# Three reorderings in the ramp of a two-layer attention kernel

### What is the reference?

```python
# first layer
u = gelu(cond @ W_proj + b_proj)
x = x + (u @ W_u)[:, None, :] + einsum('bnd,dc->bnc', x, W_e)
# second layer, X2 = x
Q1, K1 = X1e @ Wq1 + bq1, X1e @ Wk1 + bk1        # X1e: cond, the same in every row
Q2, K2 = X2 @ Wq2 + bq2, X2 @ Wk2 + bk2
V = concatenate([X1e, X2], -1) @ Wv + bv
A = softmax(Q2 @ K2.T * s) - alpha * softmax(Q1 @ K1.T * s)
x = x + A @ V
```

### What does the change do?

Three things are moved; no instruction is added or taken away. (1) `vector_product(u_ps, wp_in, condT)` goes into `rows_of_x1(0)`, between its products with x_l and its products with w_l. (2) `rows_of_x1(2)` goes ahead of `values(1)`. (3) `t_high(1)` goes ahead of `normalise(0)` on ScalarE and `t_low(1)` ahead of `blocks(0)` on VectorE.

```diff
@@ TensorE, rows_of_x1(i), between the group with x_l and the group with w_l
                 if i == 0:
+                    pe.wait_ge(ld["cond"], 16)
+                    pe.wait_ge(ld["wp"], 16)
+                    vector_product(u_ps, wp_in, condT).then_inc(prep_pe["u"], 1)
                     pe.wait_ge(prep_sb["wl"], 1)
@@ TensorE, the ramp
             rows_of_x1(0)
-            pe.wait_ge(ld["cond"], 16)
-            pe.wait_ge(ld["wp"], 16)
-            vector_product(u_ps, wp_in, condT).then_inc(prep_pe["u"], 1)
             pe.wait_ge(ld["wq1"], 16)
@@ TensorE, the loop
                 queries(i + 1)
+                if i == 0:
+                    rows_of_x1(2)
                 pe.wait_ge(vl_done, i + 1)
                 pe.wait_ge(bias_done, i + 1)
                 values(i + 1)
...
-                rows_of_x1(i + 2)
+                if i >= 1:
+                    rows_of_x1(i + 2)
@@ ScalarE
                 exponent(i)
                 if i == 0:
+                    t_high(1)
                     act.wait_ge(prep_sb["p1_columns"], 1)
                 normalise(i)
-                t_high(i + 1)
+                if i >= 1:
+                    t_high(i + 1)
@@ VectorE
                 denominator(i)
+                if i == 0:
+                    t_low(1)
                 blocks(i)
-                t_low(i + 1)
+                if i >= 1:
+                    t_low(i + 1)
```

### Where does the old version spend its time?

The page is one execution under the profiler, slowest core; times in us unless marked ns, Lnnn a source line. Parts: engine busy times, 40 slices in busy tenths (PEclk is TensorE's granted clock), DMA queues, the critical chain, the costliest instruction groups (busy, mean ns, idle before and its releaser), DMA issues.

```text
span 246.7 us, 5498 instructions
## 1 busy us (share of the span) xinstructions
PE 241.3 (98%) x2003; PEld 239.3 (97%) x2003; DVE 162.8 (66%) x385; ACT 155.6 (63%) x400; POOL 119.3 (48%) x102
## 2 busy tenths in 40 slices
PE   7999999999999999999999999999999999999994
PEld 6899999999999999999999999999999999999994
DVE  2266777766676677666667766676677666666664
ACT  4545566667766566677666667766666677665673
POOL 2471466555446665544566644445665444462220
PEclk9999999999999999999999999999999999999999
DMA  6900434355542554555453454553544455433204
GB/s 208 370 26 0 132 103 161 125 168 172 150 149 77 170 165 151 172 170 170 128 168 97 159 155 151 171 149 116 157 155 143 146 163 172 129 127 118 98 28 144
DMA packets 32714, 35.26 MB, mean 143 GB/s; under 512 B 4016, under 2 KB 19632, under 8 KB 32688
## 3 DMA queue, kind: packets, MB, share of 16 engines
q1 hardware_dynamic: 32256, 34.75, 44.5%
q10 hardware_dynamic: 432, 0.17, 0.3%
HBM read 18.65 MB, written 16.25 MB: 141 GB/s over the span
## 4 chain that ended last, share of the span: by engine, by line
PE 96%; DMA 1%; DVE 1%; issue 0%; DVEq 0%; SPq 0%
PE o_ps L284 37%; PE v_ps L284 19%; PE s_ps L284 19%; PE t_ps L284 18%; PE o_ps L278 1%; DMA we_in<-in_we_rows 1%; PE v_ps L407 1%; PE s_ps L278 1%; DVE w_l L636 0%; PE v_ps L362 0%; DVE x_l L629 0%; DVE w_h L626 0%; DVE o_sb L751 0%; PE t_ps L352 0%; DVE we_in L631 0%
## 5 line engine op out<-in xcount | busy, mean ns | idle before, releaser
L251 POOL TENSOR_TENSOR a_l<-a_keys,a_h 128x512 fp32r<-128x512 f32 x30 | 38.7, 1289 | 101.6 <-ACT a_h L494 101.6
L499 ACT ACTIVATE e_nat<-s_ps,exp_bias 128x256 f32<-128x256 f32 x64 | 29.8, 470 | 66.9 <-DVE exp_bias L609 66.9
L263 POOL TENSOR_TENSOR x_h<-x_col,zeros 128x512 fp32r<-128x512 f32 x31 | 40.1, 1292 | 14.2 <-DMA x_col<-in_x_columns 7.4
L595 DVE STREAM_TRANSPOSE a_blocks<-a_cut 128x512 f32<-128x512 f32 x30 | 21.3, 712 | 34.9 <-ACT a_cut L509 34.9
L265 POOL TENSOR_TENSOR x_l<-x_col,x_h 128x512 fp32r<-128x512 f32 x31 | 40.4, 1304 | 2.4
L509 ACT ACTIVATE a_cut<-e_nat,neg_alpha_p,r_den 128x256 f32<-128x256 f32 x60 | 32.8, 594 | 7.1 <-DVE r_den L613 7.1
L575 DVE SCALAR_TENSOR_TENSOR x_l<-o_ps,rT,x_h 128x256 fp32r<-128x256 f32 x64 | 28.0, 480 | 13.5 <-ACT x_h L479 13.5
L582 DVE SCALAR_TENSOR_TENSOR t_l<-t_ps,h0T,t_h 128x256 fp32r<-128x256 f32 x64 | 28.1, 480 | 2.0 <-ACT t_h L485 1.8
L479 ACT ACTIVATE x_h<-o_ps,rT 128x256 fp32r<-128x256 f32 x64 | 26.9, 472 | 3.2 <-PE o_ps L284 1.4
L485 ACT ACTIVATE t_h<-t_ps,h0T 128x256 fp32r<-128x256 f32 x64 | 26.1, 457 | 1.4 <-PE t_ps L284 1.4
L284 PE MATMUL v_ps<-wv_h,x_h 128*128 128x258 f32 x128 | 26.2, 286 | 0.2
(11 more groups left out here) (104 smaller groups left out, 516.4 us busy)
## 6 DMA issues: line engine op xcount, KB each, us to landing
x_col<-in_x_columns SPq DMA_DIRECT2D x32, 256.0 KB, 3.1
out<-o_sb SPq DMA_DIRECT2D x31, 256.0 KB, 3.4
a_dram<-a_blocks SPq DMA_DIRECT2D x30, 256.0 KB, 2.2
a_keys<-a_dram SPq DMA_DIRECT2D x120, 64.0 KB, 2.0
wv_in<-in_wv_rows SPq DMA_DIRECT2D x2, 256.0 KB, 5.9
wk2T_in<-in_wk_columns SPq DMA_DIRECT2D x1, 257.0 KB, 4.9
we_in<-in_we_rows SPq DMA_DIRECT2D x1, 256.0 KB, 3.3
wp_in<-in_wp_rows SPq DMA_DIRECT2D x1, 256.0 KB, 3.5
```

The lines of the kernel that those rows point to most:

```text
L251: nc.gpsimd.tensor_tensor(a_l[:, i % 2].rearrange("p k (s b j) -> p (k s) b j", s=ST, b=QB), keys_of(i), a_h[:, i % 2].bitcast(F32).rearra ...
L263: nc.gpsimd.tensor_tensor(x_h[:, j % 2], x_col[:, j % NX], zeros[:], ALU.add).then_inc(xh_done, 1)
L499: last = activation(e_nat[:, s, :], s_ps[:, s, :], ACT.Exp, bias=exp_bias[:, s:s + 1], accum_out=den[:, s:s + 1])
```

### What were the times without the change?

| what | us |
|---|---|
| time, median of 3 runs | 248.85 (248.45 to 253.37) |
| the profiled execution, its own time | 249.08 |
| its span | 246.7 |
| TensorE busy | 241.3 (98%) |
| VectorE busy | 162.8 (66%) |
| ScalarE busy | 155.6 (63%) |
| GpSimd busy | 119.3 (48%) |

### What happened to the run time?

The changed kernel takes 248.12 us (median of 22 runs, 247.48 to 253.07), the kernel before 248.56 us (median of 22, 248.37 to 253.37). By the medians that is 0.44 us. The prediction was 247.8 us and a gain of 1.1 us.

What follows compares the result with a forecast made beforehand. The prediction took TensorE to bound the kernel and summed three closed gaps, 0.7 + 0.28 + 0.13 = 1.1 us, taking 248.85 to 247.75. It forecast 247.8 us, range 247.2 to 248.7.

Steps and rivals of the forecast that it cites:

- TensorE bounds the ramp, so closing its gaps shortens the whole: From about 10 us TensorE is busy nearly throughout, so a gap closed in the ramp moves everything behind it earlier.
- cond's projection, 0.81 us, fits the gap ahead of the w_l group and saves 0.7 us: Ramp: run at 6.21 to 7.02 us between the x_l and w_l groups, it lets wu start 0.7 us earlier.
- one execution's gap of 0.64 us: Ramp: TensorE is free for 0.64 us between the x_l group and the w_l group, which waits for the DVE's w_l.
- The two gaps of the loop, 0.28 and 0.13 us: TensorE's waits in batch 1: values for exp_bias, 0.28 us, and scores for t_h, 0.13 us; both counted as gain.
- The later blocks of batch 0 are covered, since a_h is read only at 32.7 us: Loop: a_cut, the blocks and the store to DRAM come some 0.4 us later, but a_h(0) is read late enough.
- The chance of a wait for the moved loads: Ramp: wk2 and wq2 land by 8.8 us, so the chain rT, x1_h, h also comes 0.7 us earlier.
- The strongest case against, 249.3 us through late blocks, exp_bias and t: Loop: late blocks(0) delay exp_bias(1), t_h(2) and a_l(0), growing later gaps beyond the ramp's gain; no separate chance given.

### Why was the prediction right, and where it was too high?

The prediction was 247.8 us, from 247.2 to 248.7, and a gain of 1.1 us. The measured 248.12 us lie in that range, but the gain is 0.44 us by the medians and 0.6 by the ratio, about half of what was said. What gained is the projection of cond, which now runs on TensorE where it had waited for w_l.

**TensorE bounds the ramp, so closing its gaps shortens the whole.** Right. In the two profiles the changed kernel gained 0.65 us up to the product of wk2 and wq2 and 0.25 us more up to the scores of batch 3, and behind that TensorE kept its 7.1 us for each batch; from the first x W group to the end it was 241.54 us before and 240.67 after.

**cond's projection, 0.81 us, fits the gap ahead of the w_l group and saves 0.7 us.** Right in mechanism, and right in size at full pace: 0.65 us. It is the main cause of the measured gain: with that move alone the kernel was 0.45 us faster (ratio 0.9982, interval 0.9970 to 0.9994), and with the two loop parts alone 0.15 us (ratio 0.9994, not clear of zero).

**The step that failed was to take one execution's gap of 0.64 us for the gap of all.** The gap has its full 0.64 us only when TensorE is already at full pace at 5 us. TensorE starts at half pace: its 15 idle matmuls take 415 ns each, and the same matmul later 280. When the pace rises differs between executions. In one profile, of the kernel with the projection moved alone, the first four matmuls of the ramp still took 385 to 552 ns, and 0.33 of the 0.65 us were gone. Before the change such a slow start costs nothing as long as it is shorter than the wait for w_l: in a profile with the two loop parts alone the first group took 0.74 us in steps of starts instead of 0.58, and the product of wk2 and wq2 came 4.86 us after it as ever. After the change the wait is full, and the slow start goes straight into the time. Two more things bear this out. With 8 idle matmuls instead of 15, so that the whole stretch ran at the slow pace, the wait for w_l had vanished from the kernel before, and both kernels took 7.68 us over it: a gain of 0.00. And sorted by the mean granted clock of the execution, the kernel before has a median span of 246.7 us at 1.000 (42 executions) and 246.8 at 0.998 or 0.999 (19; two at 0.993 left out), the changed kernel 245.9 (13) and 246.35 (8). Where the mean clock was below 1.000 the change gave 0.45 us, elsewhere 0.8. Six variants with 15 idle matmuls fit this: in the four that have the projection moved the median span is 0.3 to 0.6 us longer below 1.000, in the two that do not have it moved 0.1 to 0.2. The sorting is a correlation of few executions (1 to 8 at 0.998 or 0.999 in each of these kernels but the kernel before), and the clock is a poor witness of the pace at the start: both profiles with a slow first group read 1.000.

So the mechanism is shown, and how much of the median it takes is not. The stages of the profiles add up to a span of 245.8 us for the changed kernel at full pace: 5.13 to the first group, 4.20 to the product of wk2 and wq2, 9.28 to the scores of batch 0, 19.75 to those of batch 3 and 207.4 to the end. Its median is 246.2. How much of these 0.4 us a late rise of the pace takes is open, and not every long span is its work. In one profile of the changed kernel, with the keys of batch 0 replaced by a tile already there, the ramp ran at full pace and the span was still 246.1 us, because w_e landed later and the first group started at 5.38 us instead of 5.03. Where the projection is not moved, a late start passes through as well (the w_l group followed the first group by 1.69 us in each of three profiles), so it explains single executions, not why the changed kernel is less even.

**The two gaps of the loop, 0.28 and 0.13 us, add up to 0.41.** The sum was mis-sized, and the two are not two terms. In the five profiles with both parts in and the keys in time the pair gave 0.25 to 0.31 us. With t of batch 1 put back behind the normalise, the closed gap of 0.28 us came back as a wait for t, and the scores of batch 1 were not a hundredth earlier relative to those of batch 0: both waits hang on one chain of ScalarE, exponent, normalise, t. With both parts in, TensorE was 0.59 us ahead at the scores of batch 1, more than the 0.41, since the two matmuls behind a wait are slower as well (0.34 us from start to start before the scores' second group, instead of 0.24). But 0.30 us of it came back one batch later. exp_bias of batch 1, behind the later blocks of batch 0 on VectorE, came forward by only 0.29 us; the values of batch 2 found it ready with 0.10 us to spare instead of 0.41, and t of batch 2, which in the kernel before was ready just as TensorE came to it, kept TensorE waiting for 0.14 us. The six profiles with both parts in and 15 or 20 idle matmuls agree: 5.66 or 5.67 us from the scores of batch 0 to those of batch 1, and 6.93 to 6.96 from there to batch 2, against 6.26 and 6.65 before. The prediction saw that t of batch 2 was just in time, but kept it for the case that goes wrong.

**The later blocks of batch 0 are covered, since a_h is read only at 32.7 us.** Right in the profile after, and wrong in one other. The room from the end of the transpose to the cast of the keys fell from 6.97 to 6.37 us, and in one profile, of the changed kernel with 20 idle matmuls, the trip through DRAM ended 6.90 us after the transpose; TensorE lost 0.5 us there. With the loop parts alone and batch 0's keys replaced by a tile already there, one of eleven executions was above 246.6 us, against four of ten. Yet doing so in the whole change left its ratio at 0.9976. So the keys can cost a single execution its gain; that they make the tail is not shown with so few, and they do not explain the median.

**The chance of a wait for the moved loads**, which was the first explanation tried for the spread, is not what the profiles show: in those of the kernels with the projection moved wq2 had landed by 8.5 us at the latest, and its product started at 9.24 us at the earliest. With two loads fewer the spans stayed at 245.7 to 246.8 us, though wq2 landed hardly sooner by it (7.7 us against 7.8).

**The strongest case against, 249.3 us through late blocks, exp_bias and t**, did not come: its mechanism appeared and cost 0.30 us, but not more than the gain.

### What carries over to other kernels?

A wait seen in one trace may be the reserve that keeps other executions on time. Before filling it, ask what varies ahead of it (here the engine's pace after the start), and expect the gain to be that of the trace only in the executions that are like it. Where two waits hang on one chain of another engine, moving the work of one can move the time into the other; count the chain's gain once, and look for the next consumer that was just in time.

### What did the runs show of the hardware?

The pace of TensorE at the start is not seen in the granted clock. In the profile of the kernel before with 8 idle matmuls, the stretch from 5 to 15 us has matmuls at half pace and reads a granted clock of 1.00. Columns are the stretch, its length, busy time and count, then the granted clock, the share of the DMA engines and GB/s:

```profile
5.00:10.00 5.00, 4.97 (x24) 1.00 1.04 377
10.00:15.00 5.00, 5.00 (x20) 1.00 0.46 171
18.70:24.00 5.30, 5.30 (x47) 1.00 0.02 3
```

The Trainium skill, "TensorE: Matmul & The Clock Gate", section "Seeing it yourself", warns that the clock's trace events have been observed to be unreliable, and these rows agree. Durations are the better witness: in those runs four matmuls of 256 columns step 0.85 us, 213 ns each, and at full pace 0.47 us, 117 ns each. The Trainium skill, "TensorE: Matmul & The Clock Gate", section "Back-to-back issue gap", states for an isolated matmul a step of columns divided by 1.2 GHz when cold, and of columns divided by 2.4 GHz plus 2.5 ns when warm. For 256 columns estimates from these are 213 and 109 ns; the trace agrees with the first and is 8 ns above the second.

Seven idle matmuls fewer, 1.5 us of work, left TensorE idle for 1.7 to 1.8 us ahead of the first group, and it then ran at half pace up to some 17 us in one profile and 21 us in the other, though busy without a break: the time of the kernel before went from a median of 248.65 us to 249.13 in the best of four executions and to 253.3 and more in the other three. With 15, the rise was seen at about 4.5 us in the profile after (the shortest idle matmul has 333 ns) and behind 5 us in another.

The trip of 256 KB of blocks through DRAM took 2.0 us from the issue of the store to the issue of the keys' loads, and the loads, issued as four in 1.75 us, landed 1.9 to 2.7 us after their issue in the profile after. The Trainium skill, "DMA: Bandwidth & Descriptors", section "Anatomy of one DMA — SWDGE (gpsimd) path", puts a DMA issued by GpSimd at about 2.0 us plus its bytes at 436 GB/s. For 256 KB an estimate from this is 2.6 us; the store here goes through SyncE's queue, not that path, and took 0.6 us less. In the profile with 20 idle matmuls one load landed only 3.5 us after its issue, and the trip ended 6.90 us after the transpose; in the profile after it had ended within 6.37.
